# Store waits moved to their readers, expert inner rows turned by DMA, the last stage's first pair prepared early

**Profiler page.** The page is one execution under the profiler, slowest core; times in us unless marked ns, Lnnn a source line. Parts: engine busy times, 40 slices in busy tenths (PEclk is TensorE's granted clock), DMA queues, the critical chain, the costliest instruction groups (busy, mean ns, idle before and its releaser), DMA issues. The chain is left out here.

```text
span 1077.6 us, 27303 instructions
## 1 busy us (share of the span) xinstructions
PE 992.3 (92%) x9430; PEld 771.8 (72%) x9430; DVE 708.8 (66%) x1684; ACT 558.0 (52%) x1139; POOL 547.6 (51%) x737
## 2 busy tenths in 40 slices
PE   4999999769999799999999999949999987999998
PEld 3666666548888566666666666628999976989897
DVE  6999999757777344444444445558888854565653
ACT  5999999723555233333332222335445526766664
POOL 6777777204765489999990393246655301000000
PEclk9999999979999899999999999969999998999999
DMA  4555444346998655544211111323444211111110
GB/s 140 159 161 160 153 154 139 99 152 202 380 376 300 192 177 181 167 162 162 60 60 50 49 51 51 103 75 118 145 139 142 84 50 49 60 41 59 39 50 30
DMA packets 113818, 137.96 MB, mean 128 GB/s; under 512 B 12352, under 2 KB 102432, under 8 KB 111904
## 3 DMA queue, kind: packets, MB, share of 16 engines
q1 hardware_dynamic: 104464, 101.63, 29.9%
q0 software_dynamic: 9232, 34.67, 9.5%
HBM read 83.96 MB, written 52.30 MB: 126 GB/s over the span
## 5 line engine op out<-in xcount | busy, mean ns | idle before, releaser
L1116 ACT CAST hT<-HT 128x512 f16<-128x512 f32 x71 | 41.6, 586 | 185.5 <-PE HT L1058 185.5
L1065 PE MATMUL Ye<-wm,hT 128*128 x852 | 105.2, 273 | 1.7 <-DVE hT L1150 1.5
L1065 PE MATMUL Ge<-wm,xT 128*128 x426 | 104.8, 383 | 1.0 <-DVE xT L1154 1.0
L1065 PE MATMUL Ue<-wm,xT 128*128 x426 | 104.7, 382 | 0.0
L1065 PEld LDWEIGHTS Ye<-wm,hT 128*128 128x128 f16 x852 | 83.0, 98 | 25.9 <-issue 3.1
L936 POOL DMA_INDIRECT xs_d<-ht,slot x64 | 67.2, 1050 | 61.0 <-DVE slot L852 29.7
L1873 ACT ACTIVATE gf<-H,bup,wdesc 128x256 f32<-128x256 f32 x128 | 71.9, 564 | 50.2 <-DVE g L1842 33.8
L1901 PE MATMUL H<-T6s,wm 128*128 128x256 f16 x768 | 95.8, 276 | 1.4 <-DVE T6s L1837 1.4
L1913 PE MATMUL Y<-wm,g 128*128 128x256 f16 x768 | 93.8, 273 | 1.4 <-DVE g L1842 1.4
L1842 DVE SCALAR_TENSOR_TENSOR g<-gf,g 128x512 f16<-128x512 f32 x64 | 44.3, 692 | 69.7 <-ACT g L1878 69.7
L353 DVE TENSOR_REDUCE nmx<-S 128x8 bf16<-128x1024 f32 x64 | 78.4, 1225 | 10.0 <-PE S L532 7.1
(11 more groups left out here) (280 smaller groups left out, 2474.2 us busy)
## 6 DMA issues: line engine op xcount, KB each, us to landing
stage<-in_L_ffn_W_dram SPq DMA_DIRECT2D x24, 512.0 KB, 8.9
xs_d<-zeros SPq DMA_DIRECT2D x36, 256.0 KB, 2.6
ys_d<-ye SPq DMA_DIRECT2D x71, 128.0 KB, 1.7
xe<-xs_d SPq DMA_DIRECT2D x69, 128.0 KB, 2.2
bw<-in_L_ffn_up_weights_dram POOLq DMA_DIRECT2D x7, 1024.0 KB, 5.6
bw<-_L_ffn_down_weights_dram POOLq DMA_DIRECT2D x7, 1024.0 KB, 5.2
xb<-in_x_dram SPq DMA_DIRECT2D x32, 128.0 KB, 2.4
cb<-in_ctx_dram SPq DMA_DIRECT2D x32, 128.0 KB, 2.7
```

The costliest lines, as they stand in the source:

```text
L1065: last = nc.tensor.matmul(bank, left[:, xp, c, :], wm[:, kind, bass.ds(e, 1), wp, c * width:(c + 1) * width], start=i == 0 and c == 0, sto ...
```

**Old kernel.**

- median of 3 runs: 1080.74 us
- the profiled execution: 1079.54 us, its span 1077.6 us
- PE busy: 992.3 us, 92% of the span
- DVE busy: 708.8 us, 66%
- ACT busy: 558.0 us, 52%
- POOL busy: 547.6 us, 51%
- DMA: 137.96 MB, 128 GB/s on the mean

**Reference program.**

```python
x = x + _L0_xattn_ref(_layernorm(x), ctx_1024, ctx_1024)          # 16 heads, softmax(q k) v
x = x + _L0_ffn_ref(_layernorm(x), Wr, rb, W1, W2, W3, Ws1, Ws2, Ws3)
x = x + _L1_xattn_ref(_layernorm(x), ctx_1024, w_cq, ..., W_l, b_l)
x = x + _L1_ffn_ref(_layernorm(x), W_exp, ..., up_weights, down_weights, W_con, ...)

# _L0_ffn_ref: 8 experts, the top 2 of each row, and a shared one
_, idx = jax.lax.top_k(logits + rb, K)
w = jax.nn.softmax(jnp.take_along_axis(logits, idx, axis=-1), axis=-1)
h = jnp.einsum('bsd,edh->bseh', x, W1) * jax.nn.silu(jnp.einsum('bsd,edh->bseh', x, W3))
expert_out = jnp.einsum('bseh,ehd->bsed', h, W2)                  # weighted by w, plus the shared one

# _L1_xattn_ref: scores of c against q, softmax both ways
x = jnp.concatenate([c, c2q_att, c * c2q_att, c * q2c_att], axis=-1)
z = x @ W_l.T + b_l

# _L1_ffn_ref: 256 -> 1024, ten butterfly steps, gelu, ten butterfly steps, 1024 -> 256
h = jax.nn.gelu(butterfly(h, up_weights, D_HIDDEN) + up_bias, approximate=False)
y = butterfly(h, down_weights, D_HIDDEN) @ W_con + b_con
```

**Patch.**

- Waits for stores move. `x1`, `h1`, `hr` and `zeros` become tiles that outlive the first stage. The waits at the ends of blocks go; SP waits ahead of the last load of `hp`/`xr` and of `ht`, ahead of the loads of `ax` (tile `NE - 6`), POOL ahead of its second load of butterfly weights and ahead of the first gather, SP at t = 0 of the last stage.
- Start: ACT loads its table with a dummy activation; DVE takes the first statistics ahead of the wait for the constants; POOL's `ks` of tile 0 waits for `xn`, and the rest of its `qs` comes ahead of `va`.
- Experts: from tile 32 (`BY_DMA`) on, ACT and DVE split `he` into `hs` in SBUF, and SP turns `hs` into `hT` by one transposing DMA of 128 x 1024 f16 (256 KB), in the place of the four transposes on PE. Ye comes two tiles later for all tiles, `hT` has three buffers. The folds use the bank of `HT`, which is then free: the bias at tile 34 (when 86 steps of POOL's chain are done), two folds per tile at 35 to 38 and 47 to 50.
- Third attention: pair 0 of `x3_d` is loaded at i = 4, its statistics, root and norm are at i = 6, 8 and 10 (the norm in place in `first`), PE transposes it at the last pair, ACT and DVE split it into `T6s0`, ACT loads the Gelu table at the end. The last stage leaves these steps out for pair 0 (`turns`).

```diff
@@ stage 2, SP
+                            if t + 4 == NP - 1:
+                                for j in range(2):
+                                    sp.wait_ge(s_h1Tst[j], 16 * (NB // 2))
+                                    sp.wait_ge(s_x1st[j], 16 * (NB // 2))
...
-                    for j in range(2):
-                        sp.wait_ge(s_ast[j], 16 * (NP // 2))
@@ stage 1, ACT
+                    act.wait_ge(s_k0, 2)
+                    A.activation(spare[:, 2, 0:1], ident[0:1, 0:1], ACT.Exp)
@@ stage 3
-            hT = sb("hT", [P, 2, 2, HC, P], F16)
+            hs = sb("hs", [P, 2, 2, H], F16)
+            hT = sb("hT", [P, 3, 2, HC, P], F16)
...
+            BY_DMA = 32
+            FOLD_AT = 2 + 14 * 6
+            MIXED_AT = FOLD_AT + 3 * FC // 2 * 6
...
-            MID, LATE = 43, 64
+            FOLD_UP, FOLD_DN, LATE = 34, 46, 60
...
+                            for j in range(2):
+                                sp.wait_ge(s_ast[j], 16 * (NP // 2))
...
+                        if BY_DMA <= t < NE:
+                            sp.wait_ge(s_hl4, BASE_L + t + 1)
+                            sp.wait_ge(s_ye, t - 2)
+                            sp.dma_start_transpose(hT[:, t % 3, :, :, :].rearrange("p l c n -> p (l c) n"),
+                                                   hs[:, t % 2, :, :].rearrange("p l n -> p (l n)")).then_inc(s_hT[t % 2], 16)
...
-                    for j in range(2):
-                        sp.wait_ge(s_yst[j], 16 * ((NE + 1 - j) // 2))
...
-                        if t >= 0:
+                        if 0 <= t < BY_DMA:
                             pe.wait_ge(s_he, t + 1)
...
+                        if t >= 2:
+                            if t - 2 < BY_DMA:
+                                pe.wait_ge(s_hl4, BASE_L + t - 1)
                             else:
+                                pe.wait_ge(s_hT[t % 2], 16 * ((t - 2 - BY_DMA) // 2 + 1))
...
+                            product(Ye[t % 2][:, :], hT[:, (t - 2) % 3, :, :, :], 2, experts.pop(t - 2), HC, D).then_inc(s_ye, 1)
...
+                        if t > BY_DMA:
+                            act.wait_ge(s_he, t)
...
+                            nc.scalar.copy(hs[:, (t - 1) % 2, HI, :], he[:, (t - 1) % 2, :]).then_inc(s_hh4, 1)
...
+                        if BY_DMA < t <= NE:
+                            dve.wait_ge(s_hh4, t)
+                            nc.vector.tensor_tensor(hs[:, (t - 1) % 2, LO, :], he[:, (t - 1) % 2, :], hs[:, (t - 1) % 2, HI, :],
+                                                    ALU.subtract).then_inc(s_hl4, 1)
@@ stage 4
-                        if i == NP - 2:
+                        if i == 4:
                             sp.wait_ge(s_x3st[0], 16)
                             sp.dma_start(first[:, :, :], pair(x3_d, 0)).then_inc(s_first, 16)
-                    for j in range(2):
-                        sp.wait_ge(s_x3st[j], 16 * (NP // 2))
...
+                    for j in range(2):
+                        pool.wait_ge(s_yst[j], 16 * ((NE + 1 - j) // 2))
...
+                        if i == NP:
+                            dve.wait_ge(s_x6h, 2)
+                            for j in range(2):
+                                STT(T6s0[:, LO, :, j, :], Tc[:, :, j, :], XS, T6s0[:, HI, :, j, :], ALU.mult,
+                                    ALU.subtract).then_inc(s_e6, 1)
...
+                        if i == NP - 1:
+                            pe.wait_ge(s_n6, 2 + BASE_1)
+                            pe.wait_ge(s_cT, NP)
+                            for j in range(2):
+                                for c in range(C):
+                                    last = nc.tensor.transpose(Tc[:, c, j, :], first[:, j, c * P:(c + 1) * P], ident[:, :])
+                                last.then_inc(s_t6, 1)
```

More of the change, by code:

```diff
@@ L108, in build_program @@
         xq = per("xq", [P, 2, D])
+        x1 = per("x1", [P, 2, D])
+        h1 = per("h1", [P, 2, D])
+        hr = per("hr", [P, 2, 2, C, P], F16)
+        zeros = per("zeros", [P, 2, D])
         turn = [0]
@@ L990, in build_program @@
             Ye = [ph.enter_context(nc.psum_tensor(f"Ye{i}", [P, D], F32)) for i in range(2)]
-            XT, Wf, Bf = XB[:, 0:C, :], XB[:, C:2 * C, :].rearrange("p c n -> p (c n)"), XB[:, C, 0:FC]
+            XT, WB = XB[:, 0:C, :], HT[:, :, :].rearrange("p (i c) n -> p i (c n)", i=2)
+            Wf, Bf = [WB[:, i, :] for i in range(2)], WB[:, 0, 0:FC]
             s_xe = sems("s_xe", 4)
@@ L1016, in small_weights @@
                             sp.dma_start(bias3[:, i:i + 1], as_rows(b, 1)).then_inc(s_w5, 16)
-                    for t in range(-2, NE + 1):
+                    for t in range(-2, NE + 2):
                         if t == 8:
@@ L1081, in _ @@
                     input_rows(0)
-                    before = None
-                    for t in range(NE + 1):
-                        e = pe.value_load(tile_expert[0:1, t:t + 1], min_val=0, max_val=E - 1) if t < NE else None
+                    experts = {}
+                    for t in range(NE + 2):
+                        if t < NE:
+                            e = experts[t] = pe.value_load(tile_expert[0:1, t:t + 1], min_val=0, max_val=E - 1)
                         inner_rows(t - 1)
@@ L1608, in _ @@
                         plain(i + 1)
+                        if i == NP - 1:
+                            act.wait_ge(s_t6, 2 + BASE_2)
+                            for j in range(2):
+                                nc.scalar.mul(T6s0[:, HI, :, j, :], Tc[:, :, j, :], XS).then_inc(s_x6h, 1)
                         if i == -2:
@@ L1745, in build_program @@
             whole = lambda t: isinstance(t, int)
+            turns = lambda t: onp(t) and not (whole(t) and t == 0)
             s_n6, s_t6, s_e6, s_a6, s_o6, BASE_1 = s_xn, s_tq, s_eq, s_rc, s_x1, NB
@@ L1758, in body @@
                         if onp(t + 4):
+                            if whole(t) and t == 0:
+                                for j in range(2):
+                                    sp.wait_ge(s_x3st[j], 16 * (NP // 2))
                             if due(2 * t + 2):
@@ L1827, in body @@
                                 dve.wait_ge(s_t6, 2 * t + BASE_2)
-                            rows = first if whole(t) and t == -1 else x6[:, a, :, :]
                             for j in range(2):
-                                nc.vector.tensor_scalar(n6[:, a % 2, j, :], rows[:, j, :], mv6[:, a, j, 0:1],
+                                nc.vector.tensor_scalar(n6[:, a % 2, j, :], x6[:, a, j, :], mv6[:, a, j, 0:1],
                                                         rs6[:, a, j, 1:2], ALU.subtract, ALU.mult).then_inc(s_n6, 1)
                         for q in range(FC // 2):
-                            if q == 2 and onp(t + 1):
+                            if q == 2 and turns(t + 1):
                                 for j in range(2):
```

175 lines of the change are left out of this document (95 added, 80 removed).

**Estimate beforehand.** PE bounds the experts (330.64 of 331.00 us busy), with waits at block ends. Terms -16.7 + 0.9 + 0.3 - 2.8 - 0.7 + 0.4 - 6.2 - 1.0 = -25.8 from 1079.54 gave 1053.7, as a median 1055 us; range 1046 to 1069.

**Outcome.** The kernel now needs 2.4% less time.

The changed kernel takes 1054.57 us at the median of 6 runs (1052.19 to 1058.75), the kernel before 1080.28 (1079.51 to 1081.39): a ratio of 0.9762, 95% interval 0.974 to 0.9783. That is 0.4 us from the forecast of 1055. The profiled execution of the changed kernel is its fastest, 1052.19 us, with a span of 1050.1; against the one before (1079.54) that is 27.35 less, where the sum said 25.8. So the sum is 1.5 us short against the profile, and the nearness of the median to 1055 owes something to the profile standing 2.4 us under its median, where 1.2 was allowed for.

A forecast was written before the change was run, and what follows sets the result against it.

The forecast's parts named there:

- The beat: Experts from tile 32: PE loses 0.44 us per tile over 38 tiles, -16.7 us, leaving a beat of 4.12.
- D: Landing time of the turned copy by DMA in the experts, taken as 3.2 us from a plain 256 KB transfer.
- rival D: Experts: PE's 0.44 us becomes a wait for the next xT; sum -9.1, time 1072 us; chance 0.03.
- The limit of 5.5: Experts: the turned copy may land up to 5.5 us after its split before it stretches the beat.
- The other folds run as before: Experts: folds other than the first, two per tile, were taken to run as before; no term in the sum.
- SP's queue ... costed at nothing: Experts: the turned copy between each tile's xe load and ys store was taken to cost nothing, covered by one beat.
- First fold, +0.3: Experts: fold moved from tile 43 to 34, needing POOL's block-diagonal rows with 1.0 us of slack; +0.3 us (0 to +1.5).
- End of the shared stage, -2.8: Shared stage's end: acc's store wait of 1.8 us goes, PE's clock gives back 1.0; -2.8 us (-1.8 to -4.7).
- Tail, +0.9: Experts' end: one Ye of 1.31 us falls into the wait for the last turned copy; +0.9 us.
- End of the third attention, -6.2: Third attention's end: POOL's earlier last root removes the 5.0 us wait, H of pair 0 starts earlier; -6.2 us (-4 to -9.2).
- End of the experts: Experts' block end: the 1.3 us wait for ys moves to POOL, half of it gained; -0.7 us (0 to -1.3).
- What would show it: Changed profile: landing under 5.5 us, beat 4.12, only the last Ye waiting on DMA, no SP store waits, H within 1.5.

**Why the prediction was right, point by point.**

- **The beat.** 4.12 us and 38 times 0.44 held, and so did D (3.0 measured, 3.2 taken). For that D two tiles behind were enough: PE is busy 30.00 of 30.00 us in the middle of these tiles, so rival D's wait for xT did not come either. The limit of 5.5 is borne out only in the main: with copies landing after up to 8.3 us, two tiles behind gave 1057 us, and three tiles behind, with copies of up to 10.5, 1038; but one more copy ahead, which by the reckoning stays within 5.5, already lost 14. The estimate from the Trainium skill, "VectorE: DVE Perf Modes", section "The three transpose paths", was 10.5 us for eight blocks; the measured 3.0 decides.
- **Folds and loads, not in the sum.** "The other folds run as before" was wrong in its price: two folds in a tile add 0.86 together (beat 4.98), where before one added some 0.7 in each of 16 tiles (beats of 5.2 to 5.4): 4.7 us gained. "SP's queue ... costed at nothing" was wrong the other way: the bunch of loads ahead of a copy cost 3.3. That the one made up for the other was luck.
- **First fold, +0.3:** 0.97 in this profile, and more in others (a beat of 10.70 in the run with ACT late against 5.82 with no wait), because PE, now faster, comes to POOL's rows early: its Ue of tile 34 begins 6.5 us sooner than before (523.38, now 516.87), POOL's rows are done only 1.6 sooner (520.88, now 519.25). The slack of 1.0 was read without PE's own gains in it.
- **End of the shared stage, -2.8:** measured -4.6. The 1.8 was right. The clock was taken at 1.0, of up to 2.9; in this execution it came to 2.8, in the run with the wait back to 2.4.
- **Tail, +0.9:** measured +2.4. The mis-sized step is the Ye that I let fall out of the way of the last Ue. It did leave at the front, in tile 1, but there PE only waited for `he` in its place (0.23 us gained of 1.31). At the end the chain from `he` to the last Ye is 2.36 longer: D stands in the place of HT, and DVE first does a `ye`, which holds the difference up by 0.25.
- **End of the third attention, -6.2:** measured -7.7 at T(1), of which the last stage gives 0.9 back, so 6.7 in all. The 1.2 allowed for PE's clock has its answer in that 0.9: the low clock falls on pair 1, at 0.58, behind T(1) and not ahead of it. The mechanism, POOL's late root, is shown by the pair of runs with one late instruction.
- **End of the experts, third attention, start:** each within 0.4 of its term.
- **What would show it:** all signs came but for one tile: the copy behind the bunch of loads landed after 5.7, over 5.5, and Ye waited for it.
- **The range** held; the sum of the errors is only -1.7 because +1.5 (tail), +0.9 (last stage) and two of +0.3 stood against -1.8 (end of the shared stage), -1.5 (end of the third attention), -0.9 (beats), -0.4 and -0.1.

**What to carry to other kernels.**

A transposition that costs PE 0.44 us per tile can go to a DMA queue if its consumer stands enough tiles behind, and "enough" is reckoned from the landing time under the worst traffic (10.5 us here), not under the median. In an in-order queue, a late item makes all behind it late, so keep bunches of loads out of it; a store that is ready also belongs ahead of a copy that is not, though that order was run only together with other edits. Where POOL works long, give DVE's two-source operations one source in PSUM, and let POOL's last instruction in a stage end some 5 us before the others do.

**What the runs showed of the hardware.**

- A transposing DMA of 128 x 1024 two-byte elements within SBUF takes SP 1.24 us to issue and lands after 3.0 (median of 39, with the DMA engines at 62%); it goes in 1056 packets of under 512 B. Beside 1 MB loads its issue took up to 4.0 and its landing up to 10.5.
- The end of the third attention comes some 5.5 us after POOL's last instruction (5.54 before, 5.53 with the late product): 5.8 us from the last x3 to H with a POOL product of 0.18 us at the end, 0.85 with a copy of 0.19 on ACT.
- A DVE difference of two SBUF tiles took 0.68 us alone and 2.0 at the median, 7.7 at most, beside POOL's products; with one source in PSUM it took 0.68 beside the same products.
- After 3.13 us of idle PE ran the next stretch at a mean granted clock of 0.59; after 1.30 to 1.34 it stayed at 1.00 in eight profiles and averaged 0.86 over 360 to 372 us in three. At the start of the last stage it ran at 1.00 after 1.57, at 0.58 after 3.50.
